# Keys and values by tiles of 128 context rows, and shared experts of four batches inside the pair loop

**Profile.** How to read it: one execution, slowest core, us unless ns; L and a number is a source line. 1 busy time by engine, 2 the same in 40 slices (tenths; PEclk the granted TensorE clock), 3 DMA queues, 4 the chain that set the end, 5 groups by cost and what they waited for, 6 DMA issues and landing times.

```text
span 518.0 us, 10480 instructions
## 1 busy us (share of the span) xinstructions
PE 481.3 (93%) x3420; PEld 438.5 (85%) x3420; DVE 378.4 (73%) x864; ACT 306.9 (59%) x561; POOL 317.2 (61%) x317
## 2 busy tenths in 40 slices
PE   6899997969999999999999978878899999999996
PEld 5467776869999999999999978868899999999874
DVE  3754647765777879799797887895986576755497
ACT  3466556446484664848467384745767787776320
POOL 5578786571543787667777655825577777777000
PEclk9899999979999999999999989877999999999999
DMA  7227209999999992110102415356666766662794
GB/s 233 83 72 254 80 10 319 305 304 339 331 307 344 324 349 111 47 46 25 70 3 92 168 63 178 109 163 228 191 221 187 216 203 208 209 193 103 274 408 150
DMA packets 33928, 97.32 MB, mean 188 GB/s; under 512 B 5229, under 2 KB 22485, under 8 KB 33109
## 3 DMA queue, kind: packets, MB, share of 16 engines
q1 hardware_dynamic: 26405, 76.43, 46.0%
q0 software_dynamic: 6912, 19.93, 10.2%
q10 hardware_dynamic: 560, 0.30, 0.3%
HBM read 74.33 MB, written 60.06 MB: 259 GB/s over the span
## 4 chain that ended last, share of the span: by engine, by line
PE 60%; DVE 12%; ACT 11%; issue 7%; POOL 6%; DMA 3%; SPq 1%; DVEq 0%; POOLq 0%; ACTq 0%
PE bank L509 39%; PE bank L721 7%; PE bank L546 4%; POOL slots L1932 3%; PE bank L566 3%; DVE acc L1701 3%; ACT hf L1044 3%; POOL choices L1952 2%; PE bank L785 2%; ACT qnT_hi L1011 1%; PE bank L587 1%; PE bank L637 1%; ACT h_hi L1050 1%; DMA zg<-slots 1%; DMA kv_z<-in_ctx 1%
## 5 line engine op out<-in xcount | busy, mean ns | idle before, releaser
L1952 POOL DMA_INDIRECT choices<-ybuf,dest_tile x80 | 78.6, 982 | 32.8 <-issue 20.1
L1932 POOL DMA_INDIRECT slots<-zrow,slot_row x64 | 69.8, 1090 | 18.5 <-issue 18.5
L1838 POOL TENSOR_TENSOR rs_n<-rs_n,half 128x16 f32<-128x16 f32 (+1 forms) x24 | 70.3, 2931 | 2.0
L509 PE MATMUL bank<-ew,zTr_hi 128*128 x320 | 61.8, 291 | 2.0 <-DVE zTr_lo L387 2.0
L509 PEld LDWEIGHTS bank<-ew,zTr_hi 128*128 128x128 f32 x320 | 51.3, 197 | 2.6 <-issue 2.4
L509 PE MATMUL bank<-ew,zTr_lo 128*128 x160 | 46.0, 288 | 0.0
L509 PE MATMUL bank<-xnT_hi,w_hi 128*128 128x256 f32 x128 | 39.5, 309 | 0.4
L509 PE MATMUL bank<-W_hi,qnT_hi 128*128 128x256 f32 x128 | 37.6, 294 | 1.1 <-DVE qnT_lo L387 1.1
L509 PE MATMUL bank<-xnT_hi,w_lo 128*128 128x256 f32 x128 | 38.1, 298 | 0.0
L509 PE MATMUL bank<-xnT_lo,w_hi 128*128 128x256 f32 x128 | 38.0, 297 | 0.0
L721 PE MATMUL bank<-w_hi,h_hi 128*128 128x256 f32 x128 | 37.6, 294 | 0.0
(11 more groups left out here) (242 smaller groups left out, 1652.4 us busy)
## 6 DMA issues: line engine op xcount, KB each, us to landing
slots<-pad_block SPq DMA_DIRECT2D x16, 2304.0 KB, 23.3
zg<-slots SPq DMA_DIRECT2D x80, 144.0 KB
fin<-choices SPq DMA_DIRECT2D x16, 512.0 KB, 11.0
ew_raw<-in_experts SPq DMA_DIRECT2D x16, 384.0 KB, 5.3
qn<-in_L_xattn_w SPq DMA_DIRECT2D x4, 512.0 KB, 4.6
acc<-in_x SPq DMA_DIRECT2D x4, 512.0 KB, 5.6
out<-acc SPq DMA_DIRECT2D x3, 512.0 KB, 2.9
choices<-ybuf,dest_tile POOLq DMA_INDIRECT x80
```

Of the source, the lines that this page charges most:

```text
L509: last = pe.matmul(out_, a, b, start=(n == 0 and m == 0), stop=(n == len(chunks) - 1 and m == 2))
L1838: return pool.tensor_tensor(dst, dst, half[0:dst.shape[0], 0:n], ALU.pow)
L1932: pool.indirect_dma_start(slots, bass.IndirectOffsetOnAxis(slot_row[:, a % 2, TOPK * t + j:TOPK * t + j + 1], 0), zrow[:, a % 2, t, :], No ...
L1952: pool.indirect_dma_start(choices, bass.IndirectOffsetOnAxis(dest_tile[:, k % 8, t:t + 1], 0), ybuf[y_slot(k)][:, t, :], None).then_inc(y_ ...
```

**Timings so far.**

| what | before |
|---|---|
| time, median of 3 | 519.89 us |
| time of the profiled execution | 519.74 us |
| its span in the profile | 518.0 us |
| PE busy | 481.3 us (93%) |
| DVE, ACT, POOL busy | 378.4, 306.9, 317.2 us |
| mean granted TensorE clock | 0.966 |
| ScalarE copy of one batch's values, 77x1024 | 1.02 us |
| GpSimd power for one batch's key norms | 2.93 us |
| loads of `fin`: first and last issue | 481.9 and 490.3 us |
| first and last add of a `fin` plane by DVE start | 491.9 and 512.7 us |
| last add on DVE ends, span ends | 514.7 and 518.0 us |

**Computes.**

```python
# x: (8, 256, 256), ctx: (8, 77, 256), HEADS = 16, DIM_HEAD = 64, INNER = 1024
Kn = Vn = layernorm(ctx, ln1_g, ln1_b)
kn = l2norm(split_heads(Kn @ wk)); v = split_heads(Vn @ wv); qn = l2norm(split_heads(Qn @ wq))
attn = einsum('bhqd,bhkd->bhqk', qn, kn)
out = einsum('bhqk,bhkd->bhqd', attn, v)
x = Q + out @ wo + bo
x = x + gelu(layernorm(x) @ w1 + b1) @ w2 + b2
# mixture of experts, 16 experts, the best 4 of each row, inner width 128, 2 shared experts
tidx, tw = route(z, router_weight, e_bias)
routed = sum over the 4 chosen experts of tw * down(silu(gate(z)) * up(z))
shared = (silu(z @ sh_gate_w.T) * (z @ sh_up_w.T)) @ sh_down_w.T
x = x + routed + shared
```

**Modification.** Keys and values are projected for five tiles of the 616 context rows (four of 128 rows, one of 104), in place of eight of 77. A batch now lies in one or two tiles; there are 12 pieces of a tile and a batch, and for each ScalarE copies the values of the tile with a 0 or 1 per row (`inside`), and `values_keys` multiplies the whole height. The first load holds two tiles. VectorE makes both halves of the low parts of `wk` and `wv`, where GpSimd made one of them. The shared experts of batches 0 to 3 run inside the pair loop, in pairs 13 to 28, by one batch of 256 rows, four pairs for each batch, all in PSUM bank 3, and VectorE adds them to `acc`. The tail keeps the shared experts of batches 4 to 7. VectorE adds all four planes of the first two blocks. The loads and splits of the shared weights and of the first `z` blocks stand earlier in the loop.

```diff
+    MID = 4
...
+    EARLY = 2
...
+        mid_hT = [[at(f"mid_hi{n}", (160768, 162816)[n], [P, NQ], F32R), at(f"mid_lo{n}", (161792, 136192)[n], [P, NQ], F32R)] for n in range(2)]
...
+        mid_h = [rowsb[:, i * NQ:(i + 1) * NQ] for i in range(2)]
...
-        vc = [part(4, 2), hf[:, 2:4, :].rearrange("p a n -> p (a n)")]
+        vm = [part(4, 2), hf[:, 2:4, :].rearrange("p a n -> p (a n)"), zrow[:].rearrange("p b t n -> p (b t n)")[:, 0:INNER],
+              at("vm_3", 126976, [P, INNER])[:]]
+        pieces = [(c, b) for c in range(CT) for b in range(NB) if b * NK < min(P * (c + 1), CROWS) and (b + 1) * NK > P * c]
+        inner_pieces = sum(b * NK > c * P and (b + 1) * NK < c * P + P for c, b in pieces)
+        first_piece = [min(j for j, (c, _) in enumerate(pieces) if c == i) for i in range(CT)] + [len(pieces)]
...
+        inside = masked[:].rearrange("p t e -> p (t e)")
...
+        def mid_step(k):
+
+            return (k - 13) // 4, (k - 13) % 4
...
+            def key_value_load(w, buffer, done):
                 for n in range(2):
                     sp.dma_start(buffer.rearrange("p (k n) -> p k n", k=KC)[:, :, n * 512:(n + 1) * 512],
                                  w.rearrange("(k p) n -> p k n", p=P)[:, :, n * 512:(n + 1) * 512]).then_inc(done[n], 16)
+
+            sp.dma_start(c0[:, 0:EARLY, :], ctx_v[0:EARLY * P, :].rearrange("(c p) d -> p c d", p=P)).then_inc(ctx_first, 16)
+            key_value_load(wk, stage[0], wk_in)
+            sp.dma_start(c0[:, EARLY:CT - 1, :], ctx_v[EARLY * P:(CT - 1) * P, :].rearrange("(c p) d -> p c d", p=P)).then_inc(ctx_loaded, 16)
+            sp.dma_start(c0[0:CLAST, CT - 1, :], ctx_v[(CT - 1) * P:CROWS, :]).then_inc(ctx_loaded, 16)
+            key_value_load(wv, stage[1], wv_in)
...
-                if k == 8:
+                if k == 5:
...
+            def height(i):
+                return P if i < CT - 1 else CLAST
+
+            def keys(i):
+                r = height(i)
+                if i > 1:
+                    pe.wait_ge(kn_made, i - 1)
+                if i == 0:
+                    pe.wait_ge(cT_split, KC)
+                if i == EARLY:
+                    pe.wait_ge(cT_split, 2 * KC)
                 for n in range(2):
...
-                        for m, (u, w) in enumerate(passes([t[:, k, b * NK:(b + 1) * NK] for t in cT],
+                        for m, (u, w) in enumerate(passes([t[:, k, i * P:i * P + r] for t in cT],
                                                           [t[:, k, n * 512:(n + 1) * 512] for t in wk_s])):
-                            last = pe.matmul(bk(2 * (b % 2) + n)[0:NK, :], u, w, start=(k == 0 and m == 0),
+                            last = pe.matmul(bk(2 * ((i + 1) % 2) + n)[0:r, :], u, w, start=(k == 0 and m == 0),
                                              stop=(k == KC - 1 and m == 2))
                 last.then_inc(k_raw, 1)
 
-            def values(b):
...
-                    last = product(bk(4 + n)[0:NK, :], lambda k: [t[:, k, b * NK:(b + 1) * NK] for t in cT],
+                    last = product(bk(4 + n)[0:r, :], lambda k: [t[:, k, i * P:i * P + r] for t in cT],
                                    lambda k: [t[:, k, n * 512:(n + 1) * 512] for t in wv_s], range(KC))
                 last.then_inc(v_raw, 1)
 
             def values_keys(b):
-                pe.wait_ge(kn_made, b + 1)
-                pe.wait_ge(v_made, b + 1)
                 if b:
                     pe.wait_ge(kv_made, b)
-                for c in range(IC):
-                    last = pe.matmul(bk2(6)[:, c * P:(c + 1) * P], vc[b % 2][0:NK, c * P:(c + 1) * P],
-                                     kn[b % 2][0:NK, c * P:(c + 1) * P], start=True, stop=True)
-                last.then_inc(m_raw, 1)
-
-            for b in range(NB):
-                keys(b)
-                if b == 0:
-                    other_context()
-                if b > 1:
-                    values_keys(b - 2)
-                if b < NB - 1:
-                    values(b)
+                own = [j for j, (_, b_) in enumerate(pieces) if b_ == b]
+                for j in own:
+                    i = pieces[j][0]
+                    r = height(i)
+                    pe.wait_ge(kn_made, i + 1)
+                    pe.wait_ge(v_made, j + 1)
+                    for c in range(IC):
+                        last = pe.matmul(bk2(6)[:, c * P:(c + 1) * P], vm[j % 4][0:r, c * P:(c + 1) * P],
+                                         kn[i % 2][0:r, c * P:(c + 1) * P], start=j == own[0] and c % 4 == 0, stop=j == own[-1] and c % 4 == 3)
+                    last.then_inc(m_raw, 1)
+
+            keys(0)
+            keys(1)
+            other_context()
+            values(0)
+            keys(2)
+            values_keys(0)
+            values(1)
+            keys(3)
+            values_keys(1)
+            values(2)
+            values_keys(2)
+            keys(4)
+            values_keys(3)
+            values(3)
+            values_keys(4)
...
+            def mid_up(u):
+                b, n = u // SH, u % SH
+                if u == 0:
+                    pe.wait_ge(e_split, E + SH)
+                    pe.wait_ge(plan_made, 2)
+                if b % BB == 0 and n == 0:
+                    pe.wait_ge(z_split, b // BB + 1)
+                if n:
+                    pe.wait_ge(hf_made, u)
+                elif b:
+                    pe.wait_ge(y_added, b)
+                for m in range(2):
+                    last = product(bk(3)[:, m * NQ:(m + 1) * NQ],
+                                   lambda k: [esh[:, n, s, k * D + m * P:k * D + (m + 1) * P] for s in range(2)],
+                                   lambda k: [v[:, b % BB, k, :] for v in z_at(b // BB)], range(KC))
+                last.then_inc(g_raw, 1)
+
+            def mid_down(b):
+                pe.wait_ge(hT_split, SH * (b + 1))
+                for t in range(TT):
+                    for n in range(SH):
+                        for i, (a, w) in enumerate(passes([u[:, t * P:(t + 1) * P] for u in mid_hT[n]],
+                                                          [esh[:, n, s, 2 * D:3 * D] for s in range(2)])):
+                            last = pe.matmul(bk(3)[:, t * D:(t + 1) * D], a, w, start=n == 0 and i == 0,
+                                             stop=n == SH - 1 and i == 2)
+                last.then_inc(dn_raw, 1)
...
             first_transposes(0)
-            values(NB - 1)
+            values_keys(5)
+            values(4)
             queries(0, 0)
-            values_keys(NB - 2)
+            values_keys(6)
             queries(0, 1)
-            values_keys(NB - 1)
+            values_keys(7)
...
+                b, i = mid_step(k)
+                if 0 <= b < MID:
+                    if i < 2:
+                        mid_up(SH * b + i)
+                    if i == 3:
+                        mid_down(b)
+            for o in range(1, SH * (TB - MTB)):
+                up(o, 0)
+                up(o, 1)
+            for tb in range(MTB, TB):
                 down(tb)
+            for tb in range(MTB, TB):
+                for m in range(2):
+                    add_plane(tb, m)
...
+            def key_squares(i):
+                r = P if i < CT - 1 else CLAST
+                act.wait_ge(k_raw, i + 1)
+                if i:
+                    act.wait_ge(k_ss, i)
+                act.activation(sq[0:r, :], bk2(2 * ((i + 1) % 2))[0:r, :], ACT.Square).then_inc(k_sq, 1)
+
+            def value_piece(j):
+                i = pieces[j][0]
+                r = P if i < CT - 1 else CLAST
+                act.wait_ge(v_raw, i + 1)
+                act.wait_ge(inside_made, 1)
+                if j > 3:
+                    act.wait_ge(m_raw, j - 3)
+                act.activation(vm[j % 4][0:r, :], bk2(4)[0:r, :], ACT.Copy, scale=inside[0:r, j:j + 1]).then_inc(v_made, 1)
+
+            key_value_hi(wv_s, stage[1], 0, wv_in, wv_hi)
+            key_squares(0)
+            key_value_hi(wv_s, stage[1], 1, wv_in, wv_hi)
+            key_squares(1)
+            other_context()
+            weights_hi(0)
+            value_piece(0)
+            value_piece(1)
+            weights_hi(1)
+            key_squares(2)
+            kv_out(0)
+            weights_hi(2)
+            value_piece(2)
+            value_piece(3)
+            value_piece(4)
+            key_squares(3)
+            weights_hi(3)
+            kv_out(1)
+            weights_hi(4)
+            value_piece(5)
+            value_piece(6)
+            kv_out(2)
+            key_squares(4)
+            kv_out(3)
+            weights_hi(5)
+            weights_hi(6)
+            value_piece(7)
+            value_piece(8)
+            value_piece(9)
+            kv_out(4)
+            queries_in(0)
+            weights_hi(7)
+            kv_out(5)
+            value_piece(10)
+            value_piece(11)
...
+                b, i = mid_step(k)
+                if 0 <= b < MID:
+                    if 1 <= i <= 2:
```

(201 more changed lines are left out.)

210 lines of the change are left out of this document (64 added, 146 removed).

**After the run.** Change in run time: +1.4%.

The changed kernel takes 528.08 us (median of four runs, 525.25 to 528.83) where the kernel before takes 519.19 us (median of four runs, 516.86 to 523.2). The ratio of the two is put at 1.0141, with a 95% interval of 1.0096 to 1.0187. The medians differ by 8.9 us and the ratio stands for some 7 us, so the change makes the kernel slower by 7 to 9 us.

The account below looks back on a forecast made before the run. TensorE was taken to bound the first stage and fill the pair loop, and VectorE to bound the tail after the change. The sum was 519.9 - 8 (first stage) + 17.3 (loop) - 6 (tail) = 523 us, range 513 to 530.

Parts of the forecast that it names:

- 8 us for the first stage: First stage: six tile products fewer save 16.7 us, more pieces cost 7.2 us; with early tile and new stalls, 8 us gained.
- the tail's gain: Tail: 37 us before, 29 to 32 us after with waits, bounded by VectorE; about 6 us given back.
- A tile of 128 context rows costs what one of 77 does: First stage: a taller tile should cost the same on TensorE, 2.78 us for keys or values.
- The moved work adds 17.3 us to a full loop: Pair loop: TensorE has no slack, so 144 moved matmuls of 256 columns at 0.12 us each add 17.3 us.

Follow-up runs that it names:

- the first stage alone: Only the change's parts on keys, values, context, x loads and pad rows, applied to the kernel before: 516.39 us, ratio 0.9928.

**Why the prediction was right, and which terms were off.**

The measured 528.08 us, against 519.19 us before, lies in the range of 513 to 530, above the likeliest 523; the prediction gave 0.36 to what came about, slower by over 1%, and more, 0.46, to a time within 1%. Its mechanism held: full price in the loop, part of the price in the tail. That 8 us for the first stage came out is luck in part, since a larger gain and a loss that was not foreseen met there; the loop was sized too low and the tail's gain too high.

Main cause of the outcome: the shared experts of four batches were moved from a place where 17 us of TensorE's work were worth 4.4 us to one where they are paid in full. In the loop, taking them out again shortened the stretch of pairs 12 to 39 from 98.2 to 79.2 us, and the kernel by 12.6 us. In the tail, leaving the same work out of the kernel before, with VectorE's steps that belong to it, was worth 4.4 us, since there most of it runs beside the loads of the planes, which can't start before the last scatter of the loop.

Point by point:

- A tile of 128 context rows costs what one of 77 does. Right: 12 matmuls took 2.80 us, and 2.78 before.
- The first stage gains 8 us. The net was 8.3 us at pair 12, but the reasoning missed a step. The stage gained 9.4 us at its end and 10.6 us by batch 2, more than was counted. Then 3.7 us were given back between batches 4 and 5: VectorE waited 2.4 us for a scatter of GpSimd that landed behind the fill of the slots with pad rows (a copy of 38 MB inside DRAM that runs in the background), because the batches came earlier and the fill started 4.7 us later (1.4 us came back before pair 12). With the first stage alone the wait was 6.0 us, the batches' lead fell from 11.1 to 3.8 us, and the kernel took 516.39 us; when the fill was started 16.6 us earlier, the lead stayed and the kernel took 506.40 us. The prediction had looked at stalls inside the stage and not at what runs beside the stages behind it. The Trainium skill says in DMA: Bandwidth & Descriptors, section "Issuing engines are not separate DMA queues", that transfers started by different engines run on the same DMA engines; the trace agrees, since GpSimd's scatter took up to 26.2 us to land beside the fill that SyncE had issued, and 2.4 to 3.0 us after it.
- The moved work adds 17.3 us to a full loop, 144 matmuls at 0.12 us. Right as a mechanism: with one pass in place of three, 96 matmuls fewer, the stretch was 11.5 us shorter with every other engine's step in place, so it was TensorE's time and not the chain over the one bank. The size was off by 3.6 us: the stretch grew by 20.9, of which 3.1 are idle time of TensorE that the prediction had put at nothing. 2.9 us are one stall of TensorE in pair 12, behind VectorE, which after waiting for a scatter to land did two splits (0.95 and 1.22 us) that the change had put there; the stall was there, 3.1 us, with the moved work taken out too. Putting the splits before that wait brought the stall to 1.4 us and the stretch to 96.5 us; the kernel took 525.73 us, a gain over 528.08 that the times alone do not show. Another 0.6 us are three waits of TensorE for the add of the batch before.
- The tail gives back 6 us, bounded by VectorE. The bound was right, the size was not: it gave 3.6, from 36.1 to 32.5 us. The sum set out from 37 us, where its own rows give 36.1 (first load at 481.9 us, end at 518.0), and it came to 30 us for the tail after, ahead of any waits. The trace has 7.9 us to the first add (7 counted), 17.1 for the 14 adds and 2.5 for the shared results (as counted), 1.4 for a product and a split of VectorE and 0.8 of its waits (neither in the sum of 30), and 2.7 to the end (3.3 counted). The loads are a second bound, level with VectorE: the last one lands at 519.19 us, and VectorE takes it up at 519.21.
- A rival for the tail is TensorE's clock. The planes of the last two blocks still pass through TensorE, which ran at a granted clock of 0.64 over the last 24 us, and 0.99 before, and took 1,101 ns for an instruction that took 592. That is not what is missing: VectorE waited 0.2 us for TensorE there, and in the kernel with the splits put before the wait, whose tail is the same code, the granted clock was 0.73 over the last 24 us, VectorE did not wait for TensorE at all, and the tail took 32.5 us too. The Trainium skill, TensorE: Matmul & The Clock Gate, part 1, has an idle array at half rate, 1.2 GHz of 2.4; the trace agrees, since after a wait of 3.5 us for a load the granted clock was 0.50 from 514 to 520 us.
- That VectorE adds all planes of the first two blocks was not tried by itself. The kernel before without four batches' shared experts still has TensorE add the fourth plane, and its tail took 32.4 us; the changed kernel without the moved work has VectorE add it, and its tail took 32.0. So little hangs on this part.

**What to carry to other kernels.**

Price moved work by the stage that it goes to and the stage that it leaves: in a loop that one engine fills, each instruction of that engine costs its time, and in a tail that waits for loads it may cost a quarter. A stage that becomes faster moves everything behind it closer to what runs in the background at its own pace, here a fill of 38 MB; look for the first wait on a transfer that shares the DMA engines with it, and start the background work earlier along with the stage. A split or a copy that does not need what lands belongs before the wait for the landing, not behind it: here that took 1.7 us off the loop.

**What the runs showed of the hardware.**

- A GpSimd scatter of 128 rows of 1,152 bytes landed after 26.2 us when 25 us of the fill were still to come, after a median of 9.9 us in the fill's last 17 us, and after 2.4 to 3.0 us when the fill was over. How long VectorE waits for it varies from profile to profile of kernels with the same first stage, 2.2, 2.4, 6.0, 6.7 and 7.1 us, and mostly follows the end of the fill: 201.3, 201.9, 205.3, 206.5 and 204.2 us (in the last of them the batches ran 13.5 us ahead, in the others 10.6 to 11.2).
- A wait of 6.2 us of TensorE at 201 us was followed by a granted clock of 0.69 from 205 to 215 us; without the wait it was 1.00 there. The wait cost more than its own length: the batches' lead fell by 7.3 us where VectorE waited 6.0, and by 3.7 us where it waited 2.4. How much of the 1.3 us on top is the clock was not isolated.
- In the tail, taking work off TensorE lowered its granted clock, from 0.99 to 0.64, 0.73 and 0.75 over the last 24 us of three kernels, and at 0.64 the fp32 matmuls that were left took 1.9 times as long. It cost no time: the tails at 0.64 and at 0.73 were both 32.5 us, since VectorE and the loads set their length.
